# The argument of the n gate's tanh goes to unused columns of a PSUM bank instead of SBUF

## The diff under test

The SBUF tile `npre` is dropped. Its 64 columns become columns 256 to 319 of the r bank of the current block, which hold nothing else during the GRU. The scan writes there, and the tanh reads from there.

```diff
-        npre = sb("npre", [P, GB, 2], f32, gru)
...
         r_cols, z_cols = ([ps[:, 0:BS * GB].rearrange("p (t j) -> p t j", t=BS) for ps in pair]
                           for pair in (r_bank, z_bank))
+        npre = [ps[:, BS * GB:(BS + 2) * GB].rearrange("p (j s) -> p j s", s=2) for ps in r_bank]
...
                     act.wait_ge(npre_ok, t1)
-                    nc.scalar.activation(nu[:, :, 0], npre[:, :, 1], ACT.Tanh).then_inc(n_ok, 1)
+                    nc.scalar.activation(nu[:, :, 0], npre[r % 2][:, :, 1], ACT.Tanh).then_inc(n_ok, 1)
...
-                    nc.vector.tensor_tensor_scan(npre[:, :, :].rearrange("p j s -> p (j s)"),
+                    nc.vector.tensor_tensor_scan(npre[r % 2].rearrange("p j s -> p (j s)"),
                                                  zr[:, :, :].rearrange("p j s -> p (j s)"),
                                                  n_bank[r % 2][:, s * 2 * GB:(s + 1) * 2 * GB], 0.0,
                                                  ALU.mult, ALU.add).then_inc(npre_ok, 1)
```

## The computation

```python
def cell(h, x):
    gi = x @ W_ih + b_ih
    gh = h @ W_hh + b_hh
    i_r, i_z, i_n = jnp.split(gi, 3, axis=-1)
    h_r, h_z, h_n = jnp.split(gh, 3, axis=-1)
    r = jax.nn.sigmoid(i_r + h_r)
    z = jax.nn.sigmoid(i_z + h_z)
    n = jnp.tanh(i_n + r * h_n)
    h_new = (1.0 - z) * n + z * h
    return (h_new, h_new)

x = x + gru(cond, x)             # 128 steps of cell
x = x + transformer_block(x, cond)
```

## The kernel as it stood

| what | before |
|---|---|
| time, median of 3 runs | 754.26 us |
| the profiled execution: span | 754.3 us |
| TensorE matmul busy | 724.2 us (96%) |
| VectorE busy | 580.0 us (77%) |
| ScalarE busy | 488.7 us (65%) |
| first and last start of the scan into `npre` | 11.3 and 266.9 us |

### Its profile

One profiled execution on the slowest core, in us unless ns is written; L12 is line 12 of the kernel. 1 busy time (PEld: TensorE's weight loads), 2 busy tenths in 40 slices (PEclk: granted clock), 3 DMA queues, 4 the chain that ended last, 5 costly groups with the idle time before them and its releaser, 6 DMA issues.

```text
span 754.3 us, 25863 instructions
## 1 busy us (share of the span) xinstructions
PE 724.2 (96%) x10644; PEld 534.1 (71%) x10644; DVE 580.0 (77%) x1625; ACT 488.7 (65%) x1665; POOL 104.7 (14%) x134
## 2 busy tenths in 40 slices
PE   6899999999999989999999999999999999999997
PEld 5688888888888766767667677676676766644554
DVE  5778877888888877777778888788887888834643
ACT  4456555665565566677777677777678777766453
POOL 0322222223232210000001011010110101000040
PEclk9899998999999999999999999999999999999999
DMA  6311121111121002222222312222222231310001
GB/s 234 102 45 45 46 69 63 45 46 44 46 62 55 3 16 43 44 43 42 46 43 43 50 37 56 38 50 44 44 43 43 43 49 37 48 25 28 29 1 56
DMA packets 77869, 36.75 MB, mean 49 GB/s; under 512 B 70539, under 2 KB 73783, under 8 KB 77751
## 3 DMA queue, kind: packets, MB, share of 16 engines
q1 hardware_dynamic: 77175, 33.52, 19.5%
q10 hardware_dynamic: 576, 1.57, 0.6%
HBM read 16.20 MB, written 2.10 MB: 24 GB/s over the span
## 4 chain that ended last, share of the span: by engine, by line
PE 83%; DVE 6%; DMA 4%; ACT 3%; issue 2%; SPq 2%; DVEq 0%; POOL 0%; POOLq 0%
PE bank L428 20%; PE bank L430 19%; PE bank L429 19%; PE bank L535 12%; PE bank L543 5%; PE bank L448 4%; DMA pT_lo<-p_lo 3%; DVE h_hi L1210 2%; SPq L307 2%; ACT zg L936 1%; DVE nu L1204 1%; PE bank L435 1%; PE bank L464 1%; PE bank L457 1%; DMA x<-in_x 0%
## 5 line engine op out<-in xcount | busy, mean ns | idle before, releaser
L428 PE MATMUL bank<-y_hi,w_hi 128*128 128x512 f16 (+2 forms) x496 | 140.6, 301 | 0.3 <-DVE qk_lo L1187 0.2
L430 PE MATMUL bank<-y_lo,w_hi 128*128 128x512 f16 (+2 forms) x496 | 140.8, 302 | 0.0
L429 PE MATMUL bank<-y_hi,w_lo 128*128 128x512 f16 (+2 forms) x496 | 140.7, 302 | 0.0
L535 PE MATMUL bank<-h_hi,whh_hi 128*128 128x16 f16 x1536 | 110.9, 173 | 14.1 <-DVE h_hi L1210 11.7
L535 PEld LDWEIGHTS bank<-h_hi,whh_hi 128*128 128x128 f16 x1536 | 89.5, 96 | 36.7 <-DVE h_hi L1210 34.5
L996 ACT ACTIVATE prob<-bank,nmx 128x128 f32<-128x128 f32 x256 | 90.4, 366 | 29.7 <-DVE nmx L1285 29.7
L535 PE MATMUL bank<-h_hi,whh_lo 128*128 128x16 f16 x1536 | 108.7, 172 | 0.0
L535 PEld LDWEIGHTS bank<-h_hi,whh_lo 128*128 128x128 f16 x1536 | 90.0, 96 | 0.1
L428 PE MATMUL bank<-w_hi,y_hi 128*128 128x128 f16 x512 | 89.1, 219 | 0.5 <-DVE v_lo L1289 0.5
L429 PE MATMUL bank<-w_hi,y_lo 128*128 128x128 f16 x512 | 89.1, 219 | 0.0
L430 PE MATMUL bank<-w_lo,y_hi 128*128 128x128 f16 x512 | 89.1, 219 | 0.0
(11 more groups left out here) (156 smaller groups left out, 2161.6 us busy)
## 6 DMA issues: line engine op xcount, KB each, us to landing
stage<-in_weights SPq DMA_DIRECT2D x16, 640.0 KB, 3.9
x<-in_x SPq DMA_DIRECT2D x16, 128.0 KB, 3.8
out<-xr SPq DMA_DIRECT2D x3, 512.0 KB, 3.1
xr<-in_ada_r SPq DMA_DIRECT2D x1, 1024.0 KB, 7.6
pT_hi<-p_hi SPq DMA_TRANSPOSE x64, 2.4
pT_lo<-p_lo SPq DMA_TRANSPOSE x64, 2.5
xr<-in_W_ih ACTq DMA_DIRECT2D x2, 384.0 KB, 3.8
xr<-in_W_hh ACTq DMA_DIRECT2D x2, 384.0 KB, 5.8
```

Of the source, the lines that this page charges most:

```text
L428: mm(ps, w[0], a[0], start=start, stop=False, skip_group_check=True)
L429: mm(ps, w[1], a[0], start=False, stop=False, skip_group_check=True)
L430: return mm(ps, w[0], a[1], start=False, stop=stop, skip_group_check=True)
L535: nc.tensor.matmul(out(m0 + m), half[:, k, (m0 + m) * P:(m0 + m + 1) * P], h_hi[:, k * B:(k + 1) * B, 1], start=False, stop=False, skip_gr ...
```

## On the chip

Run time stayed within half a per cent, down by 0.39%.

The changed kernel takes 751.76 us (median of 14 runs, 750.06 to 755.26) beside 754.0 us for the kernel before (14 runs, 752.93 to 758.51). The ratio is 0.9961 with a 95% interval of 0.9945 to 0.9977: 2.9 us off (1.7 to 4.1). It weighs all the runs; the two medians lie 2.2 us apart. By this the execution profiled before, with its span of 754.3 us, took an estimated 756.1 us, 2 us above the median of its kernel.

A forecast was written before the change was run, and what follows sets the result against it. The prediction took the chain of the GRU's step to bound the kernel where the change acts. About 20 ns of the tanh's 34 ns in 92 steps, or 1.8 us, gave 752.5 us, range 750.2 to 755.2.

The forecast's parts named there:

- a loss that does not exist: At the start of `h_hi`: part of the tanh's 34 ns lost behind the product of z and the old state.
- 20 ns a step: At the start of `h_hi`: about 20 ns gained in each of 92 steps, or 1.8 us.
- The step's chain binds the GRU: In the GRU: TensorE's next weight load waits for `h_hi`, 34.5 us in all, 0.375 us in each of 92 steps.
- Only 92 of 128 steps wait for it: In the GRU: 92 steps can gain; in the other 36 TensorE's filler work hides the chain and nothing is gained.
- The tanh gets 34 ns shorter: On ScalarE: the tanh takes 234 ns from SBUF, the same-sized sigmoid 200 ns from PSUM, so 34 ns less per tanh.
- The scan stays about as long and has room: On VectorE: the scan stays at about 0.29 us and ends 0.05 us before the tanh starts.
- the forecast for the other side: On VectorE: the scan's PSUM write takes about 0.1 us longer, some 20 ns remain in 92 steps, about 756 us.
- The product of z and the old state competes with the tanh: Ahead of `h_hi`: 3.1 us gained over 92 steps if the tanh binds, nearly nothing if the product does.

## Review

### Why the time was predicted rightly, though two steps and a size were off

The change saved 2.9 us (1.7 to 4.1), and it did so because the tanh reads PSUM faster than SBUF and the next state waits for the tanh. With the tanh alone moved to PSUM and the scan left writing SBUF, the kernel took 751.5 us beside 755.35 (ratio 0.9954); with the scan alone moved, 754.95 (0.9988, an interval that holds 1). The 752.5 us forecast (1.8 us saved) lay close to the 751.76 measured. That is partly luck: the tanh was taken to gain more than it did, and a loss that does not exist was taken off again, so that 20 ns a step stood for a measured 25; and too few steps were counted.

- *The step's chain binds the GRU: held.* TensorE's weight load for the next step waits for `h_hi` (the state's upper half, VectorE's last scan of the chain), and what comes off the chain comes off the step, but for the sixth step of a block (below).
- *Only 92 of 128 steps wait for it, and TensorE's filler work (products of the next block and of the queries and keys) hides the chain in 36: missed.* The 92 came from the list of waits, where idle time too short to be listed is missing. In the trace before, the next step's first weight load starts 52 to 54 ns behind the end of `h_hi` in all but 11 of 127 intervals. The gain shows in seven of the eight steps of a block, 22 to 28 ns in the median of each; in the sixth the median gains nothing.
- *The tanh gets 34 ns shorter, as far as the sigmoid from PSUM: mis-sized.* It went from 234 to 207 ns, so 27 ns. The Trainium skill, "VectorE: DVE Perf Modes", section "The TRN2 errata — SBUF-src ops pay a fixed extra latency per instruction", gives ScalarE 224 cycles of fixed cost from SBUF and 172 from PSUM at 1.2 GHz, which makes 43 ns as an estimate. The trace agrees with the direction; the measured 27 ns decides the size.
- *The scan stays about as long and has room: held in the ordinary steps.* It grew from 286 to 294 ns, far from the 0.1 us that the forecast for the other side had feared, and still ended 42 ns ahead of the tanh's start (50 before).
- *The product of z and the old state competes with the tanh, so only about 20 of the 34 ns arrive: missed.* Before the change the product ended 19 ns behind the tanh in the median, but it did not bind. VectorE's scan into `h_hi` has two waits, first the one for the product, then the one for the tanh (line 1206). The trace before shows the second as an instruction of its own on VectorE's queue, 21 ns long (its row stands below the list); it begins 37 ns behind the tanh's end, and the scan starts 44 ns behind its end, together about 101 ns. The wait for the product is carried by the scan itself. How soon a start follows the end that such a carried wait is for shows at the product: it starts 33 ns behind the end of z's sigmoid. So, with an estimated 33 ns on the product's side, an end 19 ns later was still ahead, and `h_hi` starts 101 or 102 ns behind the tanh both before and after. With the order of the two waits swapped, the kernel before took 756.38 us and the changed one 757.46, beside 755.35 (ratios 1.0022 and 1.0036). In both traces `h_hi` then starts 103 ns behind the product's end and the mean step is 16 ns longer than before the change, because the product now had the longer way.

The separate wait in the trace before, with its duration in ns (min/median/max) and its first and last start:

```profile
L1206 DVEq EVENT_SEMAPHORE  x128: 21/21/21, 12.0 to 267.5; - x128
```

By the measured terms the sum is about 112 steps x 25 ns = 2.8 us: more steps than the 92 forecast, and nearly the whole of a smaller saving.

From the fourth block on the sixth step gives nothing, because another chain ends there at the same time. VectorE has two jobs ahead of the scan (the one that makes the tanh's argument) in it: the sums into `xr`, then `qk_lo`, which needs `qk_hi` from ScalarE, which in turn waits for TensorE's filler products. ScalarE in the sixth step of one block, first before and then after (`x2` is two instructions merged):

```profile
199.26 0.62 ACT L912 ACTIVATE qk_hi<-bank,small 128x128 f16<-128x128 f32 x2 [0.51 <-PE bank L430]
```

```profile
195.54 0.62 ACT L912 ACTIVATE qk_hi<-bank,small 128x128 f16<-128x128 f32 x2 [0.54 <-PE bank L430]
```

VectorE in the same step, before and after:

```profile
199.47 0.45 DVE L1135 TENSOR_TENSOR xr<-x,hs 128x160 f32<-128x160 f32 x1
199.92 0.35 DVE L1187 SCALAR_TENSOR_TENSOR qk_lo<-bank,small,qk_hi 128x128 f16<-128x128 f32 x1
200.19 0.28 DVE L1198 TENSOR_TENSOR_SCAN npre<-zr,bank 128x64 f32<-128x64 f32 x1
```

```profile
195.72 0.46 DVE L1135 TENSOR_TENSOR xr<-x,hs 128x160 f32<-128x160 f32 x1
196.20 0.35 DVE L1187 SCALAR_TENSOR_TENSOR qk_lo<-bank,small,qk_hi 128x128 f16<-128x128 f32 x1
196.47 0.28 DVE L1198 TENSOR_TENSOR_SCAN bank<-zr,bank 128x64 f32<-128x64 f32 x1
```

Before, the sums ended at 199.92 and `qk_hi` at 199.88; after, `qk_hi` ends at 196.16 and `qk_lo` starts 0.04 us behind it, 0.02 us behind the sums. The filler products did not get faster when the step before got shorter, so `qk_hi`, `qk_lo` and the scan come about 27 ns later as seen from the state, and this eats what the tanh saves. Over the last 13 blocks the median says the same: counted from the start of the `h_hi` before, the sums end at 1.069 us before and 1.070 after, `qk_lo` starts at 1.070 and at 1.098. The first three blocks show the opposite case: the first two have no `qk_lo` there, in the third `qk_hi` ends 0.38 us ahead of the sums, and in each of them the sixth step gained 27 ns. The delay shows with the tanh alone moved too (scan at 1.366 us) and not with the scan alone moved (1.338). Taking `qk_lo` out of that place in the later blocks was not tried.

### What to carry to other kernels

When two inputs of an instruction end within tens of ns of each other, the later end is not enough to say which one binds. Look which of the waits is an instruction of its own, since here its way was 101 ns against 33, and see which end keeps a constant distance to the start over many steps. A small ScalarE operation in a serial chain can be worth feeding from PSUM where columns are free: here it took 27 of 234 ns off. Count the steps on a chain by the distance from its end to the start of what waits, not by a list of waits, which leaves out short ones.

### What the runs showed of the hardware that was not expected

Of two waits ahead of a VectorE scan, the one written last stood as an instruction of its own and put the start about 101 to 103 ns behind the end that it waited for; where a wait carried by the instruction ended last, it was about 33 ns. The order of two lines of the program moved `h_hi` by 20 ns in the kernel before (from 83 to 103 ns behind the product) and by 47 ns in the changed one (from 56 to 103).

TensorE's clock fell to 1.2 GHz (0.5 of full) for stretches of 3.4 to 17.1 us at places in the GRU that differ between the six profiled executions. The 12 intervals that such a fall touches made the profiles before and after differ by 3.3 us more, which is more than the change is worth.
